# Adaptive-layernorm block: low halves of both normalised rows taken by VectorE from the PSUM bank

**Profiler page.** The page is one execution under the profiler, slowest core; times in us unless marked ns, Lnnn a source line. Parts: engine busy times, 40 slices in busy tenths (PEclk is TensorE's granted clock), DMA queues, the critical chain, the costliest instruction groups (busy, mean ns, idle before and its releaser), DMA issues.

```text
span 271.5 us, 3899 instructions; the slowest of 8 cores (268.9 to 271.5 us)
## 1 busy us (share of the span) xinstructions
PE 246.2 (91%) x1244; PEld 201.8 (74%) x1244; DVE 217.6 (80%) x528; ACT 144.6 (53%) x388; POOL 126.2 (46%) x126
## 2 busy tenths in 40 slices
PE   6993779898199979999999999999999999999984
PEld 6782557676187858888888888888888887887764
DVE  2586799989989988988887888888676867886764
ACT  4640785397053676557473837555373445445432
POOL 2031053299228688291735537283350615633560
PEclk9998699999669999999999999999999999999999
DMA  7999838570431010101010010101101010110012
GB/s 155 272 313 327 279 104 257 168 274 0 114 117 40 2 39 1 41 1 39 0 42 30 9 39 2 39 1 42 39 0 41 0 39 0 41 40 32 7 42 77
DMA packets 10680, 21.07 MB, mean 78 GB/s; under 512 B 1294, under 2 KB 1550, under 8 KB 10660
## 3 DMA queue, kind: packets, MB, share of 16 engines
q1 hardware_dynamic: 10372, 20.82, 24.1%
q10 hardware_dynamic: 288, 0.01, 0.1%
HBM read 16.63 MB, written 4.19 MB: 77 GB/s over the span
## 4 chain that ended last, share of the span: by engine, by line
PE 63%; DVE 18%; DMA 11%; ACT 4%; issue 3%; SPq 0%; POOL 0%; DVEq 0%; ACTq 0%
DVE stage L812 7%; DMA x_sb<-wv_wo 5%; PE bank_o L310 5%; PE bank_v L310 5%; PE bank_v L311 5%; PE bank_v L312 5%; PE bank_o L312 5%; PE bank_o L311 5%; PE bank_s L310 3%; PE bank_t L518 3%; DMA x_sb<-wq_wk 3%; PE bank_s L312 3%; PE bank_s L311 3%; DMA stage<-wmodT 3%; PE bank_y L312 2%
## 5 line engine op out<-in xcount | busy, mean ns | idle before, releaser
L577 ACT ACTIVATE h<-bank_t,modc 128x128 f32<-128x128 f32 x116 | 43.6, 458 | 13.4 <-PE bank_t L322 10.8
L1075 POOL TENSOR_TENSOR h2T<-h,h2T 128x512 fp32r<-128x512 f32 (+1 forms) x16 | 19.7, 1230 | 47.7 <-ACT h2T L569 47.7
L1075 POOL TENSOR_TENSOR hT<-h,hT 128x512 fp32r<-128x512 f32 (+1 forms) x20 | 24.1, 1214 | 25.6 <-ACT hT L569 25.6
L748 ACT ACTIVATE soft<-bank_s,neg_max 64x128 f32<-64x128 f32 x64 | 22.7, 356 | 20.8 <-DVE neg_max L1021 20.6
L569 ACT ACTIVATE pT<-bank_s 128x256 fp32r<-128x256 f32 x16 | 6.2, 385 | 41.6 <-PE bank_s L495 41.6
L812 DVE CUSTOM_DVE_ANT_0 stage<-stage,r_row 128x512 f32<-128x512 f32 x24 | 26.9, 1171 | 1.1 <-DMA stage<-wmodT 1.1
L310 PE MATMUL bank_v<-vo_w,hT 128*128 128x512 f32 x68 | 26.7, 392 | 0.0
L311 PE MATMUL bank_v<-vo_w,hT 128*128 128x512 f32 x68 | 26.6, 392 | 0.0
L312 PE MATMUL bank_v<-vo_w,hT 128*128 128x512 f32 x68 | 26.5, 389 | 0.0
L310 PE MATMUL bank_s<-hT,uT 128*128 128x256 f32 x64 | 19.4, 304 | 7.1 <-DVE uT L927 7.1
L1079 POOL TENSOR_TENSOR rstd<-ve,minus_half 128x1 f32<-128x1 f32 x12 | 7.7, 646 | 36.4 <-DVE ve L773 36.4
(11 more groups left out here) (261 smaller groups left out, 711.7 us busy)
## 6 DMA issues: line engine op xcount, KB each, us to landing
stage<-wmodT SPq DMA_DIRECT2D x6, 1024.0 KB, 9.8
x_sb<-x SPq DMA_DIRECT2D x16, 256.0 KB, 7.0
out<-x_sb SPq DMA_DIRECT2D x15, 256.0 KB, 2.1
x_sb<-wv_wo SPq DMA_DIRECT2D x4, 512.0 KB, 15.0
x_sb<-wq_wk SPq DMA_DIRECT2D x3, 512.0 KB, 8.1
stage<-wT SPq DMA_DIRECT2D x1, 1024.0 KB, 10.9
x_sb<-wq_wk SPq DMA_DIRECT2D x2, 256.0 KB, 3.2
r_row<-bo SPq DMA_DIRECT2D x1, 256.0 KB, 7.5
```

Source lines behind the costliest of these rows:

```text
L577: last = act.activation(dst[:, k, :], src[:, chunk(k)], ACT.Identity, bias=modc[:, bias, k:k + 1], scale=modc[:, scale, k:k + 1])
L748: last = act.activation(dst[rows, keys], scores[rows, keys], ACT.Exp, bias=neg_max[rows, half + w:half + w + 1], scale=SCALE, accum_out=su ...
L1075: return pool.tensor_tensor(dst, src, high.bitcast(F32), ALU.subtract)
```

**Timings so far.**

| | before |
|---|---|
| time, median of 3 runs | 274.36 us (272.69 to 295.73) |
| time of the profiled execution | 273.37 us |
| span of its slowest core | 271.5 us |
| TensorE matmul (PE) busy | 246.2 us, 91% |
| VectorE (DVE) busy | 217.6 us, 80% |
| ScalarE (ACT) busy | 144.6 us, 53% |
| GpSimd (POOL) busy | 126.2 us, 46% |

**Task.**

```python
mod = (silu(c) @ wmod).reshape(8, 6, 1, 512)
sa, ca, ga, sb, cb, gb = (mod[:, i] for i in range(6))
ga = (2 * (ga >= 0) - 1) * maximum(abs(ga), 0.25)     # gb likewise
h = layernorm(x) * (1 + ca) + sa
x = x + ga * window_attention(h, Wq, bq, Wk, bk, Wv, bv, Wo, bo)
    # windows of 128 rows, one every 64; softmax over a window; outputs averaged over the windows of a row
h = layernorm(x) * (1 + cb) + sb
x = x + gb * (h @ W.T + b + h @ (up_aux @ lora_up @ lora_down @ down_aux).T)
```

**Patch.** ScalarE's affine step no longer writes to h1 and h2, but back into the PSUM bank that it reads; both tiles of SBUF are gone. ScalarE takes the high half from that bank, and VectorE, no longer GpSimd, takes the low half from it (`low_h1`, `low_h2`). A bank is thus free for the next transposes when the low half is made, and TensorE waits for `h1_lo` and `h2_lo` where it waited for `h1_made` and `h2_made`. The half tiles at the ends of the ring are copied by ScalarE from `hT` itself, high and low (`copy1`), and tile 0 is no longer copied. GpSimd keeps its other work. Left out of the diff are declarations alone.

```diff
@@ -81,8 +81,6 @@
         n1 = sb("n1", [P, D])
         n2 = sb("n2", [P, D])
-        h1 = sb("h1", [P, CH, P])
-        h2 = sb("h2", [P, CH, P])
         soft = sb("soft", [P, 3, 2 * P])
         exp_a, exp_b, prob = soft[:, 0, :], soft[:, 1, :], soft[:, 2, :]
...
@@ -213,21 +210,20 @@
         def copies(t):
 
-            if t % RING == 0:
+            if t == RING:
                 return [(slice(0, HALF), slice(HALF + RING * P, HALF + RING * P + HALF))]
             if t % RING == RING - 1:
                 return [(slice(HALF, P), slice(0, HALF))]
             return []
 
-        def copied(t):
-
-            return sum(bool(copies(n)) for n in range(t + 1))
-
         chunk = lambda n: slice(n * P, (n + 1) * P)
 
         halves = slice(0, D // 2), slice(D // 2, D)
         whole = (slice(0, D),)
         y_banks, last_o = (bank_y, bank_u), (bank_x, bank_v)
+
+        def t1_bank(t):
+            return first_t1[t] if t < GROUP else bank_t1
 
         def h2_parts(t):
@@ -312,12 +308,12 @@
 
                 def transpose_n1(t):
-                    src, dst = (first_n[t], first_t1[t]) if t < GROUP else (n1, bank_t1)
+                    src, dst = first_n[t] if t < GROUP else n1, t1_bank(t)
                     pe.wait_ge(n1_made, t + 1)
                     if t == 1:
                         pe.wait_ge(m_lo, m_banks.index(dst) + 1)
                     elif t > 1:
-                        pe.wait_ge(h1_made, t - 1 if t < GROUP else t)
+                        pe.wait_ge(h1_lo, t - 1 if t <= GROUP else t)
                     for k in range(CH):
                         last = pe.transpose(dst[:, chunk(k)], src[:, chunk(k)], ident[:])
@@ -481,9 +477,7 @@
                         if t == 0:
                             pe.wait_ge(row_taken, 1)
-                        elif t == 1:
-                            pe.wait_ge(h1_made, GROUP)
-                        else:
+                        elif t > 1:
                             pe.wait_ge(u_lo, t - 1)
                         project(t, range(0, CH // 2))
@@ -510,7 +504,7 @@
                         pe.wait_ge(n2_made, t + 1)
                         if t > 0:
-                            pe.wait_ge(h2_made, t)
+                            pe.wait_ge(h2_lo, t + 1 if t == N - 1 else t)
                         else:
                             pe.wait_ge(ff_summed, 2)
@@ -572,34 +566,31 @@
                     return act.activation(dst, col.unsqueeze(2).broadcast_to([P, CH, dst.shape[2]]), ACT.Copy)
 
-                def modulate(dst, src, scale, bias, made, part=slice(0, CH)):
+                def modulate(bank, scale, bias, made, part=slice(0, CH)):
+
                     for k in range(part.start, part.stop):
-                        last = act.activation(dst[:, k, :], src[:, chunk(k)], ACT.Identity,
+                        last = act.activation(bank[:, chunk(k)], bank[:, chunk(k)], ACT.Identity,
                                               bias=modc[:, bias, k:k + 1], scale=modc[:, scale, k:k + 1])
                     last.then_inc(made, 1)
 
                 def modulate1(t):
-                    dst, src = first_h[t] if t < RING else h1, first_t1[t] if t < GROUP else bank_t1
                     act.wait_ge(t1_made, t + 1)
                     if t == 0:
                         act.wait_ge(one_added, 1)
                         act.wait_ge(mod_made, summed[SA])
-                    elif t > 1:
-                        before = t - 2 if t < RING else t - 1
-                        act.wait_ge(h1_lo, before + 1)
-                        if copies(before):
-                            act.wait_ge(copy_lo, copied(before))
-                    modulate(dst, src, CA, SA, h1_made)
+                    modulate(t1_bank(t), CA, SA, h1_made)
                     act.wait_ge(h1_made, t + 1)
                     if t >= RING:
                         act.wait_ge(s_made, t - T1 + 1)
-                    high(hT[:, HI, :, slot(t)], dst[:], h1_hi)
+                    high(hT[:, HI, :, slot(t)], as_cols(t1_bank(t)[:]), h1_hi)
 
                 def copy1(t):
                     for cols, place in copies(t):
-                        if t == T1:
-                            act.wait_ge(s_made, 1)
-                        high(hT[:, HI, :, place], (first_h[t] if t < RING else h1)[:, :, cols], copy_hi)
+                        at = slot(t).start
+                        act.wait_ge(h1_lo, t + 1)
+                        for w in (HI, LO):
+                            act.activation(hT[:, w, :, place], hT[:, w, :, at + cols.start:at + cols.stop].bitcast(F32),
+                                           ACT.Copy)
 
                 def split_vo(j):
@@ -645,7 +636,6 @@
                 split_vo(1)
                 modulate1(0)
-                copy1(0)
                 split_vo(2)
                 modulate1(1)
@@ -698,8 +688,6 @@
                             act.wait_ge(one_added, 2)
                             act.wait_ge(mod_made, summed[SB])
-                        else:
-                            act.wait_ge(h2_lo, t)
                         if t == N - 1:
@@ -711,9 +699,9 @@
                             act.wait_ge(ff_made, CH)
                         for n, part in enumerate(h2_parts(t)):
-                            modulate(h2, bank_t2, CB, SB, h2_made, part)
+                            modulate(bank_t2, CB, SB, h2_made, part)
                             act.wait_ge(h2_made, t + n + 1)
-                            high(h2T[:, t % 2, HI, part, :], h2[:, part, :], h2_hi)
+                            high(h2T[:, t % 2, HI, part, :], as_cols(bank_t2[:])[:, part, :], h2_hi)
                     if s == -1:
                         act.wait_ge(row_made, ROW_GB)
@@ -733,8 +721,6 @@
                         act.wait_ge(z_row_made, 1)
                         high(z_row[:], bank_t2[:], z_row_taken)
-                    if has(t) and s > 0:
-                        copy1(t)
                     t = s
                     if has(t):
@@ -750,12 +736,14 @@
                         last.then_inc(exp_made, 1)
                     if s == 0:
-                        copy1(T1)
                         act.wait_ge(bvo_made, 1)
                         act.wait_ge(mod_made, summed[SB])
                         high(bvo_row, bank_y[:], bvo_taken)
                     for t in values_at(s):
                         high_values(t)
+                    t = s + T1
+                    if has(t):
+                        copy1(t)
                     if s == 1:
                         split_ff(2)
@@ -845,6 +833,15 @@
                     dve.wait_ge(qk_hi, 2 * j + 2)
                     low(uT[:, LO, 0, j, :], qk_raw[:, j, 0, :], uT[:, HI, 0, j, :], wq_lo)
+
+                def low_h1(t):
+                    dve.wait_ge(h1_hi, t + 1)
+                    low(hT[:, LO, :, slot(t)], as_cols(t1_bank(t)[:]), hT[:, HI, :, slot(t)], h1_lo)
+
+                def low_h2(t):
+                    dve.wait_ge(h2_hi, t + len(h2_parts(t)))
+                    for part in h2_parts(t):
+                        low(h2T[:, t % 2, LO, part, :], as_cols(bank_t2[:])[:, part, :], h2T[:, t % 2, HI, part, :], h2_lo)
 
                 low_qk(0)
@@ -896,19 +893,23 @@
                 dve.wait_ge(z_step, 1)
                 dve.reduce_sum(kap_parts[:, 1:2], z_ca[:], AX_X).then_inc(z_step, 1)
+                low_h1(0)
                 modulation(GA, stage[:, 0])
                 low_vo(2)
+                low_h1(1)
                 gates(GA, 0)
                 dve.wait_ge(gate_step, 4)
                 dve.wait_ge(wo_lo, 1)
                 dve.tensor_copy(ga_rep, gate_c[:].unsqueeze(2).broadcast_to([P, CH, P])).then_inc(rep_made, 1)
                 normalise1(3)
                 low_vo(3)
+                low_h1(2)
                 dve.wait_ge(kap_summed, 1)
                 dve.tensor_copy(kap_c[:], bank_u[:, 0:1]).then_inc(kap_taken, 1)
                 dve.tensor_scalar(z_sum[:], bank_u[:, 1:2], -1.0, None, ALU.mult).then_inc(kap_taken, 1)
                 variance1(GROUP)
                 variance1(GROUP + 1)
+                low_h1(3)
                 modulation(GB, stage[:, 0])
                 gates(GB, 4)
@@ -970,6 +971,7 @@
                         normalise1(s + 1 + T1)
                         gate_vo(3)
+                        low_h1(s + T1)
                     if s == -2:
                         variance1(GROUP + 3)
@@ -1008,6 +1011,9 @@
                             xt = x_sb[:, t, cols]
                             dve.tensor_tensor(xt, xt, y_banks[n][:, cols], ALU.add).then_inc(x2_made, 1)
+                    t = s + FF1
+                    if has(t, N - 1):
+                        low_h2(t)
                     t = s
                     if has(t):
@@ -1023,6 +1029,9 @@
                         low_values(0)
                         modulation(SB, stage[:, 0])
+                    t = s + T1
+                    if has(t) and s > 0:
+                        low_h1(t)
```

(39 more changed lines are left out.)

**Outcome.** New time over old: 1.0043, so close to no change.

The changed kernel takes 274.38 us (median of 20 runs), the kernel before, run beside it, 273.04 us (median of 20). The ratio is 1.0043, with a 95% interval of 1.0027 to 1.006: slower by 0.4%, about 1.2 us, where 0.5 us less had been forecast. (Each program has a slower state in which the cores of a die show a lower clock; it is left out of the ratio.)

What follows compares the result with a forecast made beforehand. TensorE was taken to bound the kernel from 110 us on, VectorE before. Start about -2 us, middle 0 to 1 us and last steps +1.6 us were netted to about -0.5 us: 273.5 us, range 270.0 to 277.5.

Steps and rivals of the forecast that it cites:

- The costs of single instructions: Each of 31 row subtractions takes 1.30 us on GpSimd and 0.68 us on VectorE reading a bank.
- The start: Kernel start: 1.3 us from TensorE's earlier release, another 0.7 to 1 from waits at 80 and 97 us; about -2 us.
- The step that failed: At TensorE's 7.11 us stop: GpSimd's run ends about 2 us earlier, locked VectorE product ends near 68.3 instead of 70.3.
- The transposes of x: Ahead of TensorE's 7.11 us wait: they wait for VectorE's subtraction, about 1.1 us each in two steps, swallowed by that wait.
- The middle: Middle steps: 1.36 us more VectorE work a step, against about that much idle time; cost 0 to 1 us.
- The way to the other side: Middle: VectorE has no slack, some ten steps grow by 0.6 us each; with the last steps 280 us; slower-by-over-2% chance 0.10.
- The last steps: Last four steps: VectorE's subtraction for h2T stands ahead of the row maximum, about +0.4 us a step, +1.6 us in all.
- The forecast's own sum: Whole kernel: start -2 us, middle 0 to 1 us, last steps +1.6 us, taken as net about -0.5 us.

**Why the prediction was wrong.**

The main cause of the outcome: the change wins 5.6 us at the start, where VectorE and GpSimd had stood in each other's way, gives 0.4 us of it back in tiles 1 and 2, and loses 5.0 us from tile 8 of 16 on, where the subtractions taken from GpSimd had been what kept its other work away from VectorE. With the wait alone put back that these subtractions had made GpSimd do, the changed kernel took 270.91 us instead of 274.38 (ratio to the kernel before 0.9942 instead of 1.0043); with the second norm's subtraction back on GpSimd and the first norm's left on VectorE it took 268.47 us (ratio 0.9854). Times of a tile, below, are the intervals between TensorE's transposes of prob, the softmax's result, made once for each tile.

- The costs of single instructions were right: the subtraction takes 1.30 us on GpSimd and 0.68 us on VectorE with one input in PSUM.
- The start was forecast to win about 2 us: GpSimd's run of instructions would end 2 us earlier and free a VectorE product that it had blocked for 6.70 us. The place was right and the size was not. The step that failed took it that the product would still be caught in the run. With the earlier products no longer slowed and nothing of GpSimd's in front, it began 0.18 us before GpSimd did and took 0.69 us. TensorE's wait went from 7.11 to 2.68 us. Nor was the clock in the sum: the 6.4 us behind the long wait had run at a granted clock of 0.52, and after the change the clock stayed at 1.00 there on three of the eight cores. The first transposes of prob come 5.6 us earlier, not 2: 4.6 us by the time at which TensorE is released, 1.0 us behind it (means of the cores).
- The transposes of x were said to wait 1.1 us twice, in the shade of TensorE's long wait. They did wait longer (1.8 us in all for VectorE's subtraction), and behind them TensorE still had the 2.68 us for VectorE's part of the projection to wait, so the start was not held up by them.
- The middle was given 0 to 1 us, and took 0.6 us, at tile 8; tiles 3 to 7 and 9 to 11 kept their 12.14 and 11.70 us. The size was right and the reason another: there GpSimd's additions blocked VectorE's second product of prob and its normalisation one after the other (1.39 and 1.51 us, where the kernel before had 0.48 and 1.51), and with the wait put back, at 1.39 and 0.54 us, the interval was 12.14 us again. The way to the other side that was named, ten middle steps longer by 0.6 us, came in this one step.
- The last steps were given 1.6 us, for VectorE's subtraction ahead of the row maximum. That term is real and was somewhat smaller: with the additions held back, tiles 12 to 14 were 1.1 us longer in all than in the kernel before, three steps where four had been counted, and with the second norm's subtraction back on GpSimd these 1.1 us were gone. What failed is that GpSimd's remaining work was taken to stay where it was. It moved: the addition of the bo row had waited behind a subtraction, which waited for ScalarE; freed, it runs right behind the other addition, and VectorE's second product of prob, 0.48 us long, takes 1.37 us beside it. In the kernel before, the same order on GpSimd, with nothing moved to VectorE, made the product 1.38 us and these steps 0.9 us longer each. The whole late loss was 4.3 us in tiles 8 and 12 to 14, and 0.7 us more in the tail, where TensorE waited 0.9 us for the last halves of the low part.
- The forecast's own sum did not settle the sign. Its terms, -2 us, 0 to 1 us and +1.6 us, give -0.4 to +0.6 us; the -0.5 us that was forecast takes the middle at its low end, and with it the direction. GpSimd's run at the start was read one instruction short (an addition to x, 1.28 us, was the first to block the product), and it had four copies of half tiles, 3.1 us in all, where two were counted.
- What meets what. VectorE's second product of prob and its modulation product, with both inputs in SBUF, and its first product of prob and its normalisation, which scale one SBUF tile into another, are stopped by a GpSimd addition, and end 0.15 to 0.54 us behind it; its subtractions with an input in PSUM kept their 0.68 us throughout. The Trainium skill, "SBUF — State Buffer", section "Who interferes with whom", says that a VectorE instruction with two SBUF inputs contends with a GpSimd instruction that reads SBUF, that one in a two-port mode contends with GpSimd too, and that one with at most one SBUF input outside these modes does not. The traces agree with that rule: 0.48 against 1.37 us for the one kind, 0.68 us always for the other.

Gain and loss are thus nearly even in the profiled pair: the mean span of the 8 cores is 270.1 us before and 269.8 us after. But the time is that of the slowest core, and the changed start spreads the cores. From TensorE's release behind its long wait to the transposes of prob of tile 2, every core of the kernel before took 36.6 to 36.8 us; in the changed kernel it is 35.4 to 37.7 us. The clock makes the difference. Before, it fell behind the 7 us wait on all eight cores and not again in this stretch. After, it fell behind the 2.7 us wait on five cores, to 0.66 over 5 us, and between the transposes of tiles 1 and 2 on five, to 0.76 over 7 us. The six cores with one of the two falls took 35.4 to 35.8 us, the two with both 37.2 and 37.7 us. Over 17 runs of the changed kernel the slowest core lies 2.1 us above the middle one at the median, over nine runs of the kernel before, on another chip, 1.5 us. How much of the measured 1.2 us this makes, and why one core has both falls and its neighbour one, stays open.

**What to carry to other kernels.**

When work is taken from an engine that is not the bottleneck, ask also what its waits had been holding back: the instructions behind the removed one start earlier, and may now run beside what they slow on another engine. Two engines that block each other should have their places fixed by a wait at the harmless spot, rather than by work that happens to stand in front. And read the removed collisions as well as the moved durations: a blocked instruction that just escapes the other engine's run gives back the whole block, and so an estimate that only shortens the block is a lower bound. And read more cores than the slowest: what the clock did there it did not do on the others.

**What the runs showed of the hardware that was not expected.**

- One VectorE product was blocked through five GpSimd instructions in a row, 6.70 us for one of 0.69 us, on every core of the kernel before. Elsewhere it got in between: in the changed kernel a product that met a run of four GpSimd products ran behind the second of them and took 1.75 us instead of 0.81. What decides between the two was not tried. The Trainium skill, "SBUF — State Buffer", section "Who interferes with whom", says that whichever of the two issues first holds the pair for its whole instruction; the first of these waits was longer than any single GpSimd instruction.
- A wait added to GpSimd made the kernel 1.0% faster, and moving 0.68 us of VectorE's work into a stretch in which it idled gained nothing (ratio 1.0037 against 1.0043), because GpSimd's start moved with it.
- The granted clock fell to 0.52 behind a TensorE wait of 7.11 us. Behind the wait of 2.67 us it fell on five cores of the changed kernel (0.66 over 5 us) and stayed at 1.00 on three. The later fall came on one core and not on another after nearly the same work: between 80 and 91 us TensorE was busy for 8.74 us on core 2, one of the slowest, and for 8.56 us on core 0; the next 7 us ran at 0.76 on the one and at 1.00 on the other, and the interval of tile 2 was 13.78 against 12.53 us.
